# Experts stage of a one-core transformer kernel: the fetch of a tile's input moves from SyncE's queue to ScalarE's

**Trace summary.** How to read it: one execution, slowest core, us unless ns; L and a number is a source line. 1 busy time by engine, 2 the same in 40 slices (tenths; PEclk the granted TensorE clock), 3 DMA queues, 4 the chain that set the end, 5 groups by cost and what they waited for, 6 DMA issues and landing times. The chain is left out here.

```text
span 2557.3 us, 29780 instructions
## 1 busy us (share of the span) xinstructions
PE 2040.2 (80%) x8723; PEld 1152.6 (45%) x8740; DVE 1578.7 (62%) x3319; ACT 1179.6 (46%) x1869; POOL 1327.5 (52%) x1222
## 2 busy tenths in 40 slices
PE   6879797979797976688667889878785797999782
PEld 2324242424242422277523435434353665777661
DVE  2989888988898889636636555555541511222563
ACT  4565656565656563277414554545552012333220
POOL 1888888888888888566412232222311175000753
PEclk9999999999999989989868999999898698999996
DMA  5240404040404030010033444333420424333652
GB/s 201 86 155 27 163 20 155 26 161 21 153 28 158 23 154 19 23 62 17 31 62 63 85 73 80 71 57 66 80 36 12 160 104 143 121 120 121 204 182 86
DMA packets 100268, 230.65 MB, mean 90 GB/s; under 512 B 28352, under 2 KB 45520, under 8 KB 91536
## 3 DMA queue, kind: packets, MB, share of 16 engines
q1 hardware_dynamic: 81872, 190.57, 23.2%
q0 software_dynamic: 13824, 37.77, 6.5%
q10 hardware_dynamic: 4416, 0.53, 0.2%
HBM read 152.92 MB, written 71.04 MB: 88 GB/s over the span
## 5 line engine op out<-in xcount | busy, mean ns | idle before, releaser
L612 POOL TENSOR_TENSOR m_dbu<-m_u,m_bc 128x512 f32<-128x512 f32 x512 | 637.1, 1274 | 4.5 <-POOL m_u L606 3.4
L391 PE MATMUL P<-m_g,ident 128*128 128x512 f32 x1024 | 519.7, 641 | 145.5 <-DVE m_g L690 143.8
L518 ACT ACTIVATE P<-m_z,a_neg 128x512 f32<-128x512 f32 x512 | 336.3, 683 | 341.8 <-DVE m_g L690 186.6
L391 PEld LDWEIGHTS P<-m_g,ident 128*128 128x128 f32 x1024 | 190.1, 198 | 447.1 <-DVE m_g L690 257.2
L1460 ACT ACTIVATE a_pT<-P 128x512 f32<-128x512 f32 (+1 forms) x416 | 217.2, 562 | 199.3 <-PE P L1376 68.4
L690 DVE TENSOR_TENSOR m_g<-P,m_bc 128x512 f32<-128x512 f32 x384 | 257.8, 671 | 13.9 <-PE P L391 13.8
L681 DVE TENSOR_TENSOR_SCAN P<-P,m_dbu 128x512 f32<-128x512 f32 x192 | 228.7, 1218 | 42.3 <-ACT P L518 27.9
L681 DVE TENSOR_TENSOR_SCAN P<-P,m_state,m_dbu 128x512 f32<-128x512 f32 x192 | 239.5, 1278 | 20.7 <-POOL m_dbu L612 14.5
L2147 POOL DMA_INDIRECT e_late<-e_ys,e_index x96 | 95.9, 999 | 269.4 <-DMA e_ys<-e_y 238.5
L592 POOL TENSOR_TENSOR m_g<-m_h,m_bc 128x512 f32<-128x512 f32 x128 | 164.2, 1283 | 114.1 <-PE P L391 64.3
L1347 PE MATMUL P<-a_ks,a_qs 96*128 96x512 bf16 (+3 forms) x384 | 132.1, 351 | 86.7 <-DVE a_mx L1655 27.2
(11 more groups left out here) (281 smaller groups left out, 3640.1 us busy)
## 6 DMA issues: line engine op xcount, KB each, us to landing
m_bc<-bc_scratch SPq DMA_DIRECT2D x64, 1024.0 KB, 6.8
e_xin<-e_xs SPq DMA_DIRECT2D x78, 256.0 KB, 2.8
e_ys<-e_y SPq DMA_DIRECT2D x78, 256.0 KB, 2.0
e_xs<-m_blank SPq DMA_DIRECT2D x8, 1632.0 KB, 14.2
a_scratch<-a_parts SPq DMA_DIRECT2D x16, 768.0 KB, 3.5
a_qs<-a_scratch SPq DMA_DIRECT2D x96, 128.0 KB, 5.4
a_ks<-a_scratch POOLq DMA_DIRECT2D x96, 128.0 KB, 5.2
e_wts<-in_e_w SPq DMA_DIRECT2D x16, 512.0 KB, 10.0
```

Of the source, the lines that this page charges most:

```text
L391: nc.tensor.matmul(P[:, Y[dt % 2], :], ident[:, :], g[:, r, :], start=(q == 0 and r == 0), stop=(q == 3 and r == 3)).then_inc(summed, 1)
L518: nc.scalar.activation(P[:, r, :], delta[half][:, dt, :], ACT.Exp, scale=a_neg[:, dt, q * 4 + r:q * 4 + r + 1]).then_inc(dA_ready, 1)
L612: nc.gpsimd.tensor_tensor(dbu[:, r, :], du[half][:, dt, :], bc[:, q * 4 + r, :], ALU.mult).then_inc(dbu_ready, 1)
```

**Old kernel.**

| | us |
|---|---|
| median of three runs | 2559.42 (2551.68 to 2568.48) |
| the profiled execution, its own time | 2559.14 |
| its span in the profile | 2557.3 |
| first transpose of a routed tile starts at | 2125.9 |
| last one starts at | 2497.5 |
| issue of one input fetch on SyncE, median | 0.43 |
| the same fetch, from issue to landing, median | 2.8 |

**Computes.**

```python
def experts(xt, ...):                       # xt: 4096 x 256, E = 15, K = 3
    shared = relu(xt @ sW1 + sb1) @ sW2 + sb2
    probs = softmax(xt @ router_W + router_b)
    top_p, top_i = top_k(probs, K)
    cw = zeros(n, E).at[arange(n)[:, None], top_i].set(top_p)
    h = relu(einsum('nd,edh->neh', xt, eW1) + eb1)
    ye = einsum('neh,ehd->ned', h, eW2) + eb2
    return shared + einsum('ned,ne->nd', ye, cw)
x = layernorm(x + experts(x, ...))
```

**Patch.** The fetch of tile r+4 is taken from SyncE's loop. ScalarE issues it instead, in `keep_turned`, right behind its copy of transposed tile r. ScalarE has waited there for the transposition of tile r, which read the buffer, so the wait in SyncE's `fetch` goes. The first four fetches stay with SyncE. For the four tiles whose buffers pass from the first part to the second, ScalarE waits for the second part's scatters first.

```diff
@@ -1891,9 +1891,6 @@
                     sync.wait_ge(weight_ready, 2)
                     for n in range(OWN) if r == 0 else range(OWN, SHARED):
                         sync.wait_ge(sent[n], 16 * 6)
-                if r >= RING:
-
-                    sync.wait_ge(turned, r - RING + 1)
                 sync.dma_start(xin[r % RING], xs[part_of(r)][tile_rows(r), :].rearrange("(p a) d -> p a d", a=WIDE)
                                ).then_inc(fetched[r % RING], 16)
 
@@ -1916,8 +1913,6 @@
                     if t % 4 == 3:
                         send_out(t // 4)
                         sent_out.append(t // 4)
-                if r + RING < ROUTED:
-                    fetch(r + RING)
             for c in range(len(sent_out), NCH):
                 send_out(c)
             sync.wait_ge(stored, 16 * (NCH + 1))
@@ -2088,6 +2083,17 @@
 
                     act.wait_ge(up_ready, JOB_OF["routed", r - 2] + 1)
                 nc.scalar.copy(xT[r % 2][:, :, :], P[:, r % 2, 0:2 * SLOT].rearrange("p (k n) -> p k n", n=SLOT)).then_inc(xT_ready, 1)
+                fetch_next(r + RING)
+
+            def fetch_next(r):
+
+                if r >= ROUTED:
+                    return
+                if r - RING < FIRST_TILE[1] <= r:
+                    for n in range(OWN, SHARED):
+                        act.wait_ge(sent[n], 16 * 6)
+                nc.scalar.dma_start(xin[r % RING], xs[part_of(r)][tile_rows(r), :].rearrange("(p a) d -> p a d", a=WIDE)
+                                    ).then_inc(fetched[r % RING], 16)
 
             def relu(i):
                 kind, n = kind_at(i)
```

**Effect.** Faster: a run takes 1.5% less time than it did.

With the change the kernel takes 2520.89 us (median of four, 2514.08 to 2526.78) against 2557.68 us before (median of four, 2551.68 to 2568.48). The ratio is 0.9851, with a 95% interval of 0.9804 to 0.9898: faster by 1.5%, some 37 us.

The account below looks back on a forecast made before the run. TensorE, held up by late fetches, paces the first part; gathers and layer norms the second. Savings of 26 + 3 + 4 = 33 us, about 37 with longer waits, gave 2522 us, between 2508 and 2540.

Parts of the forecast that it names:

- The main cause: First part's tiles: fetches issued some four tiles ahead of use, so TensorE's wait for the input fetch should vanish.
- The pace in the first part: First part's tiles: 3.95 us each instead of 4.41 us, over about 56 tiles, saving some 26 us.
- The few us for the longer waits: First part: a little more saved for the worst waits, lifting the sum from 33 to about 37 us.
- The second part: Gathers on GpSimd and layer norms set the pace; 3 us saved in the periods, about 4 us after the last.
- the five layer-norm periods: Second part: periods fall from 17.6 to about 16.9 us each without the fetch behind the layer-norm store, 3 us in all.
- a late fetch that falls out: Second part, after the last layer norm: the fetch at 2488.64 us leaves the path, saving about 4 us.
- What ScalarE pays: ScalarE: an added issue of about 0.43 us a tile, fitting beside the `up` that its next ReLU waits for.
- The counter-case: First part: delayed ReLU or lower clock keeps tiles near 4.4 us; 2553 us in all; within 1% had chance 0.14.
- The closing gathers: End of the stage: the last gathers, about 50 us, stay as they are.

**Why the prediction was right.**

**The main cause.** The kernel became 37 us faster (2557.68 to 2520.89 us) because the fetches are issued long enough before their use, as the prediction said. The fetch of tile r+4 was issued behind the store of tile r, hence behind VectorE's evict of r, less than one tile period ahead of its use. It landed 2.8 us (median) after its issue, and where the tile before it had not waited, TensorE wanted it 2.4 us after:

```profile
2302.36 0.69 DVE L2323 COPY e_y<-P 128x512 f32<-128x512 f32 x1 [4.42 <-PE P L2030]
...
2303.08 0.33 SPq L1903 DMA_DIRECT2D e_ys<-e_y  x1
...
2303.45 0.43 SPq L1897 DMA_DIRECT2D e_xin<-e_xs  x1
```

The transposes before this fetch began at 2301.94 us, so the next were due at 2305.83 us, 2.4 us after the issue; they began at 2306.26 us. Where a tile has waited, the next one's fetch has a longer lead, up to 3.9 us, so that the waits often skip a tile. The change issues the fetch almost four periods ahead, and no tile but the first waits for its fetch any more. That the lead does this, and not the queue or the engine that issues, is shown by moving each without the other. The lead is counted from the issue to the moment when the tile's transposes are due at an undisturbed pace of 3.89 us; the stretch is that from the first routed transpose to the first gather, which waits for 51 stored tiles; the landing is the median of all recorded fetches of that engine.

| | issued by | lead, us | landing, median us | stretch, us |
|---|---|---|---|---|
| kernel before | SyncE, behind a store | 2.4, behind a wait up to 3.9 | 2.8 | 240.6 |
| one tile ahead, issued when the copy had ended | ScalarE | 2.4 to 2.6 | 2.8 | 239.7 |
| one tile ahead, issued when the copy started | ScalarE | 3.0 to 3.2 | 3.1 | 228.6 |
| three tiles further, behind a store | SyncE | 14.1 | 3.0 | 216.8 |
| the change | ScalarE | 14.7 | 3.1 | 217.8 |

With early fetches on SyncE's old queue the kernel took 2513.67 us (ratio 0.9816, 0.9800 to 0.9832), not to be told from the change's 2520.89 us (0.9851, 0.9804 to 0.9898). With the fetch on ScalarE's queue and the old lead in the first part (the second part's fetches stayed early), it took 2538.64 us.

The Trainium skill, "DMA: Bandwidth & Descriptors", section "Issuing engines are not separate DMA queues", says that DMAs started by different engines run on the same DMA engines and interleave, and that another issuer saves only the time to issue. These traces agree: the stretch took 216.8 us with early fetches on SyncE against 217.8 us on ScalarE.

**The pace in the first part** (51 of the 78 tiles). The prediction put an undisturbed tile at 3.95 us, the mean then at 4.41 us, and the gain at 26 us over some 56 tiles. The pace became 3.89 us, GpSimd's first gather, which waits for these tiles, came 22.8 us earlier, counted from the first routed transpose, and the first layer norm another 4.0 us: 26.8 us up to the moment when 57 tiles are stored. With the early fetch for the first part's 51 tiles alone, the way from the first gather to the first layer norm stayed at 30.4 us, so those 4.0 us are owed to the tiles from 51 on. It worked to compare two starts of the same multiplication with and without a wait between them. TensorE's idle time would have told too little: it was 13 of 240.5 us (227.3 busy), yet 22.8 us were gained; the other 9.6 us came out of the busy time, which fell to 217.7 us. Busy time hides short waits: where nothing waits, the transposes begin before the records of `down` end (at 2254.75 us, while `down` runs from 2253.02 for 1.89 us, in the changed kernel), and a short wait takes away this overlap before it shows as idle time.

**The few us for the longer waits.** The prediction added about 4 us for waits longer than the usual one, to reach 30 us up to the first layer norm. They aren't there: that way gave 26.8. The second part, put at 7 us, gave 11.8. So the sum of 37 us (2522 us forecast, 2520.89 measured) has one term too large and two too small; that they cancel so closely is luck.

**The second part.** Forecast were 3 us in the five layer-norm periods, which would go to 16.9 us each, and 4 us behind the last, for a late fetch that falls out. Measured are 5.9 and 5.9. Four periods went to 16.9 us each, as forecast (2443.77 - 2376.13 = 67.6 us), from 70.5: that is the 3 us. The missing 3 us are in the fifth, which fell from 17.5 to 14.4 us. There GpSimd has only three gathers left, where the other periods have twelve, so the gathers no longer hold it, and the chain of waits before ran through a late fetch (issued at 2471.20 us, 3.15 us long). The prediction's flat 16.9 us for all five overlooked that. With the change made for the first part's tiles alone, the five periods stayed at 88.1 us and the stretch behind the last at 25.6 us, so this gain isn't a sequel of the first part's. And it isn't mainly the store of the layer-norm chunk in the way: in the kernel before with only the fetch put ahead of that store the stage was 3.9 us shorter, of the 15 us that the second part's tiles are worth.

Of the 5.9 us behind the last layer norm, some 1 to 1.5 us came with TensorE's granted clock, which the prediction's term left out. Before, TensorE stood idle for 2.56 us until the late fetch landed, and the work behind it ran at a mean granted clock of 0.64 (2491 to 2495.7 us), for the most part at the lower of its two levels; after, the clock was 1.00 in the whole stretch. The `up` in question, from the chains of waits before and after (start, us, what):

```profile
2492.32 3.35 PE P L2013 x8
```

```profile
2461.04 1.97 PE P L2008 x8
```

At a like clock the late fetch itself is worth 4.3 to 4.8 us, close to the forecast 4: the stretch took 25.1 and 25.6 us at 0.91 with the second part's fetches late, and 20.8 us at 0.92 with them early (the kernel that fetched one tile ahead in its first part). In that last one no transpose of the stretch waited for a fetch, so the clock doesn't hang on the fetches alone. Each of these figures is from one trace.

**What ScalarE pays.** Forecast was an issue of 0.43 us a tile that fits beside `up`. It took 0.33 us, beside the copy and `up`, and the ReLU still had 1.2 us of idle time ahead of it. The counter-case was another wait or a lower clock in the fetch's place. It didn't occur: up to the first gather the granted clock was 0.99 before and after. In the five layer-norm periods it did fall, from 0.94 to 0.90, but they became shorter all the same. The closing gathers kept their 47.3 us.

**What to carry to other kernels.**

Count the lead of a load, from its issue to the moment when an undisturbed consumer would want it, and compare it with the slower landings, not with the median: here a lead equal to the median landing still cost half of the loss (228.6 us for the stretch, between 217.8 without waits and 240.6 before). A buffer ring of four says nothing if the refill stands behind a later event than the one that frees the buffer; order the queue by what frees the buffer. Which engine issued mattered little here. Where a loop has several limits (here tiles, then gathers, then tiles again at its end), size the gain period by period, since the last periods of a limit are already free of it.

**What the runs showed of the hardware.**

- A DMA that stands behind a copy on ScalarE, with no wait between, was issued 0.01 us after the copy began (copy at 2256.54 us, issue at 2256.55 us), while the copy ran 0.59 us. With a wait for the copy's semaphore the issue came 0.61 us after the copy's start (2257.98 and 2258.59 us). By these rows a DMA that reads what a copy writes can't rely on standing behind it; it needs that wait (such a DMA wasn't tried here).
- The order of two DMAs of 256 KB that are issued a few tenths of a us apart mattered for both. Where a tile's store goes first (before the change; early fetches on SyncE; ScalarE's fetch behind the end of the copy) the store landed in 2.0 to 2.1 us (median) and the fetch in 2.8 to 3.0. Where the fetch goes first, by 0.3 us (the change, and ScalarE's fetch at the start of the copy), the store took 3.5 and the fetch 3.1 us. With the store first, one queue or two made no difference; with the fetch first, only two queues were run. Hardly anything waits for them in the changed kernel; why it is so wasn't tried.
